# Projection stage of a gated-attention and ternary-FFN block: first eight tiles together, transposing loads, bias through PSUM

## The edit

- The tiles 0 to 7 are projected together: steps 0 to 7 take block n = u // 2 for the tiles 0 to 3 or 4 to 7, in quarters (pieces) of the 1024 input rows.
- The weights arrive in float32 through SyncE's queue into ten staging buffers and are cast by ScalarE and GpSimd.
- From tile 8 on, a normalized tile is stored to HBM, and each group of four is read back transposed by eight transposing loads; VectorE applies scale and shift in place. Three buffers hold the groups (GBUF).
- The bias row is spread over 128 partitions once, and ScalarE copies it into a PSUM bank ahead of each group of projections, which then accumulate onto it.
- The power -0.5 takes one number a tile instead of two; the other one is computed for all tiles at the end, and the small added term is EPS2 = EPS * EPS / (1 + EPS), with (1 + EPS) ** -0.5 put into the scale.
- Column sums are made in quarters of 512 columns, the first eight tiles by block.

In the diff, removed lines are left out, since the listing above has them.

```diff
+    wstage = [at("wstage%d" % i, Q0 + 8192 * i + 4096, 1024, F32) for i in range(10)]
+    xstage = [at("xstage%d" % i, Q0 + 8192 * (10 + i) + 4096, 1024, F32) for i in range(6)]
+    nTs = [at("nTs%d" % i, Q0 + 8192 * (6 + i) + 4096, 2048, BF16) for i in range(2)]
...
+    def wcols(n, p):
+        return wqk[:, n * 4096 + p * 1024:n * 4096 + (p + 1) * 1024]
+    def wait_wcast(e, n, p):
+        e.wait_ge(g_wqk if p % 2 else a_wqk, 2 * n + p // 2 + 1)
+    GBUF = [0, 1, 2, 0, 1, 0, 1, 0]
+    def nth(G):
+        return GBUF[:G].count(GBUF[G])
+    def nTc(G, c):
+        if GBUF[G] == 2:
+            return nTs[c // 4][:, (c % 4) * 512:(c % 4 + 1) * 512]
+        return nTw[GBUF[G]][:, c * 512:(c + 1) * 512]
...
     def sync_program(e):
...
+        def load_w(n):
+            for p in range(4):
+                i = 4 * n + p
+                if i >= 10:
+                    wait_wcast(e, (i - 10) // 4, (i - 10) % 4)
+                e.dma_start(out=wstage[i % 10], in_=wqk_d[n][:, p * 1024:(p + 1) * 1024]).then_inc(ld_wqk[i % 10], 16)
+        def load_xin(t):
+            if 3 <= t < 9:
+                e.dma_start(out=xbuf(t), in_=x_d[rows(t), :]).then_inc(ld_xs[t - 3], 16)
+                return
+            if t >= 9:
+                e.wait_ge(v_xn, t - 8 if t < 12 else t - 2)
+            e.dma_start(out=xbuf(t), in_=x_d[rows(t), :]).then_inc(ld_x[t % 3], 16)
+        def store_xn(t):
+            e.wait_ge(v_xn, t + 1)
+            e.dma_start(out=xn_h[rows(t), :], in_=xn[t % 2]).then_inc(st_xn[t % 2], 16)
+        def load_raw(G):
+            if G == 2:
+                for n, p in ((1, 2), (1, 3), (2, 0), (2, 1)):
+                    wait_wcast(e, n, p)
+            else:
+                e.wait_ge(p_qk, {3: 28, 4: 32}.get(G, 16 * G - 16))
+                e.wait_ge(st_nT[GBUF[G]], 16 * nth(G))
+            for i in range(2):
+                e.wait_ge(st_xn[i], 16 * (2 * G - 2))
+            for c in range(8):
+                e.dma_start_transpose(out=nTc(G, c), in_=xn_h[G * 512:(G + 1) * 512, c * 128:(c + 1) * 128]
+                                      ).then_inc(ld_raw[GBUF[G]], 16)
+        def store_nT(G):
+            if G < 2:
+                e.wait_ge(a_nT, (16, 32)[G])
+                e.wait_ge(v_nT, (16, 32)[G])
+            else:
+                e.wait_ge(v_gb, 8 * G - 8)
+            if G == 2:
+                for h in range(2):
+                    e.dma_start(out=nT_h[G][:, 2048 * h:2048 * h + 2048], in_=nTs[h]).then_inc(st_nT[2], 16)
+            else:
+                e.dma_start(out=nT_h[G], in_=nTw[GBUF[G]]).then_inc(st_nT[GBUF[G]], 16)
+        load_xin(0)
         e.dma_start(out=identf, in_=iden_d).then_inc(ld_id, 16)
         e.dma_start(out=pp, in_=pp_d).then_inc(ld_pp, 16)
...
+        for t in range(1, 4):
+            load_xin(t)
+        load_w(0)
+        for t in range(4, 8):
+            load_xin(t)
+        for n in range(1, 4):
+            load_w(n)
+        for t in range(8, 12):
+            load_xin(t)
+        store_nT(0)
+        store_nT(1)
+        for t in range(8, NT):
+            if t % 4 == 2 and t >= 14:
+                store_nT(t // 4 - 1)
+            store_xn(t)
+            if 12 <= t + 3 < NT:
+                load_xin(t + 3)
+            if t % 4 == 3:
+                load_raw(t // 4)
+        store_nT(7)
...
     def pool_program(e):
...
+        e.dma_start(out=bqkb[0:1, :], in_=bqk_d).then_inc(ld_brow, 16)
+        def cast_w(n, p):
+            i = 4 * n + p
+            e.wait_ge(ld_wqk[i % 10], 16 * (i // 10 + 1))
+            e.tensor_copy(wcols(n, p), wstage[i % 10]).then_inc(g_wqk, 1)
         ssum3 = ssum.rearrange("p (b j) -> p b j", j=128)
...
+        def colsum(t, n, count):
+            u, k = (2 * n + t // 4, t % 4) if t < 8 else (t, n)
+            part = ssum3[:, 4 * n:4 * n + 4, :]
+            e.wait_ge(a_silu, 4 * u + k + 1)
             if t == 1:
...
+                e.tensor_tensor(out=part, in0=qk[:, 4 * n:4 * n + 4, 0, :], in1=qk[:, 4 * n:4 * n + 4, 1, :],
+                                op=ALU.add).then_inc(g_S, 1)
             else:
...
+                e.wait_ge(g_S, count)
+                e.tensor_tensor(out=part, in0=qk[:, 4 * n:4 * n + 4, t, :], in1=part, op=ALU.add).then_inc(g_S, 1)
+        def colsums_first(n):
+            for t in range(1, 8):
+                colsum(t, n, 7 * n + t - 1)
+        def powers(first, last):
+            for t in range(first, last):
+                e.wait_ge(v_st, 4 * t + 4)
+                e.tensor_tensor(out=pr[:, t:t + 1], in0=mv[:, 2 * t + 1:2 * t + 2], in1=nhalf[:, 0:1],
+                                op=ALU.pow).then_inc(g_pw, 1)
+        powers(0, 3)
+        cast_w(0, 1)
+        powers(3, 4)
+        cast_w(0, 3)
+        powers(4, 8)
+        cast_w(1, 1)
+        cast_w(1, 3)
+        powers(8, 10)
+        cast_w(2, 1)
+        cast_w(2, 3)
+        powers(10, 12)
+        colsums_first(0)
+        cast_w(3, 1)
+        cast_w(3, 3)
+        powers(12, 14)
+        colsums_first(1)
+        powers(14, 15)
+        colsums_first(2)
+        powers(15, 17)
+        colsums_first(3)
+        powers(17, 19)
+        for t in range(8, NT):
+            if t + 11 < NT:
+                powers(t + 11, t + 12)
+            for n in range(4):
+                colsum(t, n, 28 + 4 * (t - 8) + n - 3 if t > 8 else 28)
+            if t == 24:
+                e.wait_ge(v_st, 128)
+                e.tensor_scalar(out=a1, in0=mv2[:, :, 1], scalar1=EPS - EPS2, scalar2=None,
+                                op0=ALU.add).then_inc(g_pw, 1)
+                e.wait_ge(g_pw, 33)
+                e.tensor_tensor(out=a1, in0=a1, in1=nhalf, op=ALU.pow).then_inc(g_pw, 1)
...
     def tensor_program(e):
...
+        def transposes(t):
             e.wait_ge(v_xn, t + 1)
+            if t < 2:
+                e.wait_ge(a_bq, 2 * t + 2)
+            else:
+                wait_nT(t - 2 if t < 4 else t // 2)
             for c in range(8):
...
+                dst = bankT(4 + 2 * (t % 2) + c // 4)[:, (c % 4) * 128:(c % 4 + 1) * 128] if t < 4 else \
+                    bankT(t)[:, c * 128:(c + 1) * 128]
+                mm = e.transpose(dst, xn[t % 2][:, c * 128:(c + 1) * 128], identb)
             mm.then_inc(p_tr, 1)
...
+        def bias(b):
+            return e.matmul(bank(b), onesb[0:1, :], bqkb[0:1, 0:512], start=True, stop=True, skip_group_check=True)
+        def wait_nT(t):
+            if t < 4:
+                e.wait_ge(a_nT, 4 * t + 4)
+                e.wait_ge(v_nT, 4 * t + 4)
+            elif t < 6:
+                e.wait_ge(a_nT, 8 * t - 8)
+            elif t < 8:
+                e.wait_ge(v_nT, 8 * t - 24)
+            else:
+                e.wait_ge(v_gb, 8 * (t // 4) - 8)
+        def project(t, n, b, pieces):
+            i = t % 4
+            for c in range(2 * pieces[0], 2 * pieces[-1] + 2):
+                mm = e.matmul(bank(b), nTc(t // 4, c)[:, i * 128:(i + 1) * 128],
+                              wqk[:, n * 4096 + c * 512:n * 4096 + (c + 1) * 512], start=False, stop=(c == 7),
+                              skip_group_check=True)
+            if pieces[-1] == 3:
+                mm.then_inc(p_qk, 1)
         e.wait_ge(v_set, 4)
...
+        e.wait_ge(ld_brow, 16)
+        for n in range(4):
+            e.matmul(bank(4 + n), onesb[0:1, :], bqkb[0:1, 512 * n:512 * n + 512], start=True,
+                     stop=True).then_inc(p_bq, 1)
         for k in range(4):
...
+            bias(k).then_inc(p_bq, 1)
+        for t in range(3):
+            transposes(t)
+        for p in range(4):
+            wait_wcast(e, 0, p)
+            for i in range(4):
+                if p == 0:
+                    if i == 2:
+                        transposes(3)
+                    wait_nT(i)
+                project(i, 0, i, [p])
+            if p > 0:
+                transposes(3 + p)
+        transposes(7)
+        for i in range(4):
+            wait_nT(4 + i)
+            bias(4 + i)
+            project(4 + i, 0, 4 + i, range(4))
+        for u in range(2, 8):
+            n, h = u // 2, u % 2
+            for p in range(4):
+                wait_wcast(e, n, p)
                 for i in range(4):
...
+                    if p == 0:
+                        e.wait_ge(a_pre, 4 * u + i - 7)
+                    project(4 * h + i, n, 4 * h + i, [p])
+        for u in range(8, NT):
+            wait_nT(u)
+            for n in range(4):
+                e.wait_ge(a_pre, 4 * u + n - 7)
+                project(u, n, 4 * (u % 2) + n, range(4))
...
     def scalar_program(e):
...
+        def evict_T(t):
+            i = t % 4
             e.wait_ge(p_tr, t + 1)
...
+            for c in range(4 if t < 4 else 0, 8):
+                src = bankT(5 + 2 * (t % 2))[:, (c - 4) * 128:(c - 3) * 128] if t < 4 else \
+                    bankT(t)[:, c * 128:(c + 1) * 128]
+                e.activation(out=nTc(t // 4, c)[:, i * 128:(i + 1) * 128], in_=src, func=AF.Identity,
```

(172 more changed lines are left out.)

34 lines of the change are left out of this document (4 added, 30 removed).

## The computation

```python
x = x + attn(layernorm(x), ...)
x = x + ffn(layernorm(x), ...)

def attn(x, ...):
    normed = layernorm(x) * ln_g + ln_b        # so x is normalized twice
    h = silu(normed @ W_hidden + b_hidden); v, gate = split(h, 2048)
    qk = silu(normed @ W_qk + b_qk)            # 1024 -> 2048: the projection stage
    q, k = qk * os_gamma[0] + os_beta[0], qk * os_gamma[1] + os_beta[1]
    sim = einsum('bid,biD->bdD', q, k) / seq_len
    s = sum(softmax(sim, -1), -1)
    return (v * s[:, None, :] * gate) @ W_out + b_out + x

def ffn(x, W1, b1, W2, b2):                    # ternary(W): clip(round(W / mean|W|), -1, 1)
    return gelu(x @ ternary(W1).T + b1) @ ternary(W2).T + b2
```

## The kernel as it stood

| what | value |
| --- | --- |
| time, median of 3 runs | 2232.55 us (2114.35 to 2459.11) |
| time of the profiled execution | 2121.46 us |
| its span | 2119.7 us (cores 2112.7 to 2119.7) |
| TensorE busy with matmuls | 2067.1 us, 98% |
| VectorE, ScalarE, GpSimd busy | 716.2, 632.3, 414.5 us |
| granted TensorE clock, by core | 0.996 to 0.997 |

### Profiler output for the unedited kernel

How to read it: one execution, slowest core, us unless ns; L and a number is a source line. 1 busy time by engine, 2 the same in 40 slices (tenths; PEclk the granted TensorE clock), 3 DMA queues, 4 the chain that set the end, 5 groups by cost and what they waited for, 6 DMA issues and landing times.

```text
span 2119.7 us, 26628 instructions; the slowest of 8 cores (2112.7 to 2119.7 us)
## 1 busy us (share of the span) xinstructions
PE 2067.1 (98%) x10018; PEld 961.4 (45%) x10018; DVE 716.2 (34%) x964; ACT 632.3 (30%) x985; POOL 414.5 (20%) x255
## 2 busy tenths in 40 slices
PE   4999999999989999999999999999999999999999
PEld 1444444555534444444444444444444444444444
DVE  3444413357845665665666420000000000000001
ACT  2344422676643132141231331212112121203030
POOL 2566630000335235145143220000000000000000
PEclk9999999999999999999999999999999999999999
DMA  8123222787965554564454394202020202020101
GB/s 190 61 90 110 90 80 71 218 237 170 157 142 168 170 184 143 170 194 164 154 188 154 115 296 147 60 31 70 21 80 21 80 13 87 1 89 12 60 1 40
DMA packets 110957, 239.89 MB, mean 113 GB/s; under 512 B 43504, under 2 KB 43632, under 8 KB 108528
## 3 DMA queue, kind: packets, MB, share of 16 engines
q1 hardware_dynamic: 102640, 221.41, 33.1%
q0 software_dynamic: 8192, 16.79, 5.4%
HBM read 179.44 MB, written 67.11 MB: 116 GB/s over the span
## 4 chain that ended last, share of the span: by engine, by line
PE 89%; DMA 7%; DVE 2%; issue 1%; POOL 1%; SPq 0%; ACT 0%; DVEq 0%; POOLq 0%; ACTq 0%
PE psum L584 21%; PE psum L568 21%; PE psum L535 14%; PE psum L480 11%; PE psum L442 10%; PE psum L553 10%; DMA qin<-w 3%; DMA wout<-wout 2%; DMA xin<-x 1%; DVE qout L833 1%; PE psum L436 1%; PE psum L429 1%; PE psum L485 1%; DVE qout L830 1%; DMA whid<-whid 0%
## 5 line engine op out<-in xcount | busy, mean ns | idle before, releaser
L535 PE MATMUL psum<-nTr,whid 128*128 128x512 bf16 x2048 | 443.8, 379 | 1.9 <-ACT v L654 1.9
L584 PE MATMUL psum<-w2s,h 128*128 128x512 bf16 x2048 | 443.3, 379 | 0.0
L568 PE MATMUL psum<-yTr,w1s 128*128 128x512 bf16 x2048 | 443.3, 379 | 0.0
L673 ACT ACTIVATE h<-psum,pp_sb 128x512 bf16<-128x512 f32 x256 | 175.8, 687 | 650.7 <-PE psum L568 650.7
L907 DVE TENSOR_TENSOR xr<-psum,xr 128x512 f32<-128x512 f32 x64 | 44.3, 692 | 833.6 <-PE psum L584 833.6
L535 PEld LDWEIGHTS psum<-nTr,whid 128*128 128x128 bf16 x2048 | 200.2, 98 | 243.7 <-issue 2.9
L584 PEld LDWEIGHTS psum<-w2s,h 128*128 128x128 bf16 x2048 | 200.4, 98 | 241.6
L568 PEld LDWEIGHTS psum<-yTr,w1s 128*128 128x128 bf16 x2048 | 200.4, 98 | 241.6
L480 PE MATMUL psum<-qk 128*128 128x512 bf16 (+3 forms) x1280 | 239.9, 349 | 0.9 <-DVE gsb L751 0.9
L553 PE MATMUL psum<-wout,A 128*128 128x512 bf16 x1024 | 225.7, 382 | 9.5 <-DVE A L822 5.4
L442 PE MATMUL psum<-wqk_sb,nTw 128*128 128x512 bf16 x1024 | 229.6, 383 | 0.0
(11 more groups left out here) (70 smaller groups left out, 973.3 us busy)
## 6 DMA issues: line engine op xcount, KB each, us to landing
wabs<-w SPq DMA_DIRECT2D x64, 512.0 KB, 6.2
qin<-w SPq DMA_DIRECT2D x64, 512.0 KB, 4.2
xin<-x SPq DMA_DIRECT2D x32, 512.0 KB, 3.7
xr<-x SPq DMA_DIRECT2D x32, 512.0 KB, 7.7
x_h<-xr SPq DMA_DIRECT2D x32, 512.0 KB, 3.2
xr<-x_h SPq DMA_DIRECT2D x32, 512.0 KB, 3.3
out<-xr SPq DMA_DIRECT2D x31, 512.0 KB, 2.6
nT_h<-nTw SPq DMA_DIRECT2D x8, 1024.0 KB, 6.0
```

The source lines that it names most:

```text
L535: mm = e.matmul(bank(HBANK[ug % 5]), whid[u][:, c * 128:(c + 1) * 128], nTr[g % 2][:, c * 512:(c + 1) * 512], start=(c == 0), stop=(c == 7))
L568: mm = e.matmul(bank(uf % 4), w1s[j][:, c * 128:(c + 1) * 128], yTr[g % 2][:, c * 512:(c + 1) * 512], start=(c == 0), stop=(c == 7))
L584: mm = e.matmul(bank(4 + uo % 3), h1[j][:, rows(i)], w2s[j][:, n * 512:(n + 1) * 512], start=(j == 0), stop=(j == 31))
L673: e.activation(out=h1[j], in_=bank(uf % 4), func=AF.Gelu, bias=fb1[:, j:j + 1]).then_inc(a_g, 1)
```

## A guess before measuring

TensorE was taken to set the projection stage's pace: steps to 88 us, 168 us more and a 6 us stall start the Gram product near 262 instead of 295. That takes 33 us off the profiled 2121: 2088 us, range 2068 to 2118.

## Timing with the edit

The kernel now needs 1.5% less time.

| what | before | after |
| --- | --- | --- |
| executions compared | 2114.35, 2114.81 us | 2082.39, 2082.46, 2083.30 us |
| ratio, 95% interval | | 0.9849 [0.9821, 0.9878] |
| span of the profiled execution | 2119.7 us | 2080.6 us (2069.4 to 2080.6) |
| start of the Gram product, median of the cores | 295.9 us (294.4 to 296.7) | 258.0 us (254.6 to 260.6) |
| first projection matmul, median of the cores | 37.0 us | 20.4 us |

The kernel is 1.5% faster, under the bound of 2%. In some executions of any kernel the cores of one die or of both show a lower granted clock and take longer: ratios and ranges leave these out, the median of 2232.55 us in the table before (two of its three executions were such) isn't compared, and where a profiled execution is such its undisturbed cores alone are read.

A forecast was written before the change was run, and what follows sets the result against it.

The forecast's parts named there:

- the bound of 2%: Outcome classes for the whole kernel: faster by over 2% needs 42 us, chance 0.2; within 2%, 0.72; slower, 0.08.
- The start: Projection stage: with weights off the casting queue the first tile lands by 7 us; steps 0 and 1 end near 46.
- The stall for the group of tiles 8 to 11: Projection stage: at 203 GB/s these tiles land near 75 us, then are stored and read back transposed; TensorE stalls 6 us.
- GpSimd's stall: Kernel before, near 84 us: normalization waited 12.54 us for GpSimd, in undivided column sums; TensorE lost about 6 us.
- What TensorE saves in each later step: Projection stage: the later 24 steps lose 0.78 us each of bias and transposes from a period of 7.79 us.
- The 30 steps with a pace of 7.01: Projection stage after steps 0 and 1: six dense steps end at 88 us, the later 24 take 168 us.
- ScalarE has room: Projection stage: bias copies add about 0.6 us four times a step to ScalarE, which has room for them.
- The way to the slower side: Transposing loads take over 28 us a group; 10 us wait in each of five groups and later start give 2135 us; slower: 0.08.
- The later stages move forward unchanged: From the Gram product on: it starts near 262 us instead of 295, 33 us less, and later stages shift unchanged.

## Review

### Why the prediction was near in the time and wrong in its parts

The forecast was 2088 us, within a range of 2068 to 2118, worked out as 33 us off a profiled execution of 2121; measured were 2082 to 2083 us, 1.5% less than before. That the gain of 33 us lies so near the 32 that the ratio gives is partly luck: from the same profiled execution of 2121 us the gain is 39 us, and the executions compared were of 2114 to 2115. Taken against the table's median before, 2232.55 us (of three executions from 2114 to 2459 us), the same 2088 would mean 6.5% less, and that is not what the change did. A forecast should name the gain, not only the time.

Two steps of the forecast failed in kind: the start, which was put down to the first tile landing late, and a stall of 6 us for the first group that is read back transposed, worked out from a rate that didn't hold.

The main cause of the measured gain is that TensorE does less beside the projections, in a stage where its own work sets the pace. With the bias put back on TensorE alone the Gram product began 11.5 us later, with the eight transposes a step put back alone 10.3 us later. That is 21.8 of the 37.9 us by which the stage got shorter. With the weights put back on the casting queue alone it began 7.6 us later. All three together gave 29.8 us, so they add up. The last 8.1 us were not parted by a run. They hold GpSimd's stall near 84 us, the beginning (the order on VectorE and TensorE, the x buffers), and some 3 us of bias and transposes in steps 2 to 5 that were not put back.

Read from the chains of waits of the two slowest cores, the Gram product starts 38.6 us earlier, and these divide otherwise: the first two steps end at 53.6 before and at about 49 after, 4.6 us; the stall with the lowered clock behind it is 7.4 us; the other 26.7 are TensorE's own work in steps 2 to 31.

- **What TensorE saves in each later step** was put at 0.78 us times 24, about 19 us, from 7.79 less 7.01. Right in kind. The 7.01 holds the drain of the last matmul; unbroken, 32 matmuls take 6.91 us, so a step of 7.79 saves 0.88 us. The 30 steps with a pace of 7.01 made the forecast 3 us too long.
- **The start** failed. The forecast said that the first projection came at 36.81 because the first tile took 13.93 us to land behind the casting queue. It had landed before 6 us; the piece of the chain was the second tile. With the weights back in the casting queue the first projection still began at 23.6. Steps 0 and 1 were put at 46 us as their end; the chain has the next step at about 49. VectorE was not slower than forecast, as tile 7 was ready at 41.9 and not at 43; but TensorE's program puts the projections of the tiles 4 to 7 behind the transposes of tile 7, at 38.3, and took until 49 for them, in part at a granted clock of 0.73 (40 to 45 us). The first projection comes 16.6 us earlier, but step 1, whose end before was at 53.6, ends only 4.6 us earlier: the projections now begin early and wait for tiles.
- **The stall for the group of tiles 8 to 11** was put at 6 us. It is 0 on four cores, the slowest among them, where the group was ready at 87.9 and needed at 90.4, and 2.0 to 3.3 us on the other four. The step that failed is the rate. 203 GB/s was read while casting loads were counted at half of what they read, and was then applied to the float32 size of the weights; plain float32 loads moved 293 to 343 GB/s between 10 and 50 us, and the tiles 8 to 11 had landed by 57 us instead of 75.
- **GpSimd's stall** was put at about 6 us; the chain of the kernel before gives 7.4. In the kernel before, moving only the powers of tiles 7 and 8 ahead gained 2.7 us, as the wait passed on to tile 9. In the kernel after it is gone, and with whole column sums the Gram product starts no later, so the quarters are not the reason. Left are the lead of up to 11 tiles in the powers and a first part that needs only eight tiles for eight steps; no run parts these two.
- **ScalarE has room**: right. It makes 120 copies into PSUM, 72.2 us, and from 50 us on TensorE waited for none of them on any core. The room is not wide: with whole column sums, or with the transposes put back, TensorE waited up to 2.9 us for such a copy on some cores.
- **The way to the slower side**, transposing loads of over 28 us a group, did not come: eight take about 10 us of issue beside all other traffic.
- **The later stages move forward unchanged**: nearly. From the Gram product's start to the end took 1821.5 us before and 1814.4 after (medians of the cores), with single cores of either kernel between 1812 and 1825, so the slowest core decides by its own waits there. The executions of the kernel before that were compared took 2114 to 2126 us, but for one of 2147; so the ratio measured, about 32 us, and the 37.9 us at the Gram product differ by no more than the kernel before scatters. For the same reason the time of the slowest core hardly tells one part put back from another; the start of the Gram product does. What makes the later stages scatter by some 10 us was not tried.

### What to carry to other kernels

Where one engine works end to end, as TensorE did here, each operation that leaves its queue is worth its own length, and such parts add; check it by putting each back alone. A wait on a load names a tile only by its buffers' common name: look at the issue time before saying which tile was late, and look whether the program asked for a later tile first. Starting the first matmul earlier isn't the gain; what counts is when the last of the early tiles is ready. Before a rate read from a profile is applied to a size, look whether both count the same bytes. And look at every core: the slowest one never waited for the first group, and four others did.

### What the runs showed of the hardware

- A normalization on VectorE that starts beside one of GpSimd's sums of 2048 columns took 4.43 us instead of 0.81, and ended 0.6 us after the sum of 4.09; with sums in quarters of 1.2 us the mean fell from 2.0 to 1.2 us. The Trainium skill, "SBUF — State Buffer", section "Who interferes with whom", says that a VectorE instruction in a mode with two ports contends with GpSimd, and that whoever issues first gets the shared port pair for the whole instruction and the other blocks; the traces agree, as the sum began first, at 97.29 against 97.50.
- Quarters are not free: four of 1211 ns are 4.84 us, against 4.10 us whole.
- With full queues and all eight cores running, the profiled core moved 293 to 343 GB/s of plain float32 loads, and 185 to 230 GB/s, as the profile counts it, with the casting queue among them. The count takes a cast at the size that is written: with the size that was read, the first 60 us moved 17.5 MB with the casting queue and 17.75 MB without it.
- The granted clock fell where TensorE waited for a tile: in the stall of the kernel before it was busy 1.56 us of 5 from 85 to 90 us, and the clock was 0.81 there and 0.50, the lower of its two levels, in the next 5 us. That is part of what the stall costs, 7.4 us.
